# Expert biases read in place by a register instead of from a tile's weight copy

### What does this kernel compute?

```python
x = x + gnn(layernorm(x), adj, ...)      # x: (8, 1024, 128), adj: (8, 1024, 1024), fp32
x = x + ffn(layernorm(x), ...)

def gnn(x, adj, eps, W1, b1, rms_weight, W2, b2):
    agg = eps * x + einsum('bnm,bmd->bnd', adj, x)
    h = silu(rmsnorm(agg @ W1 + b1, rms_weight))          # hidden width 512
    return h @ W2 + b2

def ffn(x, Wg, bg, W1, b1, W2, b2):                       # 8 experts, the best 2 of each token
    topk_scores, topk_idx = top_k(x @ Wg.T + bg, 2)
    probs = softmax(topk_scores)
    for e in range(8):
        h = relu(x @ W1[e].T + b1[e])                     # 128 -> 512
        y = h @ W2[e].T + b2[e]                           # 512 -> 128
        out += combine[..., e:e+1] * y
```

### Which lines change?

The biases get an SBUF array of their own, `biases`, loaded once as before. A tile's copy holds W1 alone: 1,024 columns a partition instead of 1,156. ScalarE and VectorE read the expert's number of a tile into a register once a tile, and the relus and the bias addition address `biases` with it. The weights' copy of tile t keeps its wait for the first layer of tile t-4 and loses those for the relus and for `yb` of that tile.

```diff
-        expert_w = sb("expert_w", [P, E, WROW], FP32R)
-        W1e = expert_w[:, :, 0:2 * H].rearrange("p e (s h) -> p e s h", s=2)
-        biases = expert_w[:, :, 2 * H:WROW].bitcast(FP32)
-        wcur = [sb(f"wcur{i}", [P, WROW], FP32R)[:, :] for i in range(3)]
-        wcur += [sb("wcur3", [P, WROW], FP32R)[:, :]]
+        expert_w = sb("expert_w", [P, E, 2 * H], FP32R)
+        W1e = expert_w[:, :, :].rearrange("p e (s h) -> p e s h", s=2)
+        biases = sb("biases", [P, E, BROW])
+        wcur = [sb(f"wcur{i}", [P, 2 * H], FP32R)[:, :] for i in range(4)]
...
+        def expert_of(eng, t):
+            of, n = (early_table, t) if t < EARLY else (table, t - EARLY)
+            return eng.value_load(of[n:n + 1, 0:1], min_val=0, max_val=E - 1)
+
+        def biases_of(expert, cols):
+            return biases[:, bass.ds(expert, 1), cols].rearrange("p o w -> p (o w)")
...
             def load_weights(t, k, expert):
                 wait(sp, s_l1, 4 * (t - 3))
-                wait(sp, s_reluA, 2 * (t - 3))
-                wait(sp, s_reluD, 2 * (t - 3))
-                wait(sp, s_yb, t - 3)
                 sp.dma_start(wcur[k].bitcast(FP32),
...
@@ scalar
             def tile(t, k):
+                if t == EARLY + 1:
+                    act.wait_ge(s_table, 1)
+                if live(t, 1):
+                    expert = expert_of(act, t - 1)
...
-                                       bias=bcur[ku][:, CB1 + c:CB1 + c + 1]).then_inc(s_reluA, 1)
+                                       bias=biases_of(expert, slice(CB1 + c, CB1 + c + 1))).then_inc(s_reluA, 1)
@@ vector
             def tile(t, k):
+                expert_before = expert_now[0]
+                if t == EARLY + 1:
+                    dve.wait_ge(s_table, 1)
+                if live(t, 1):
+                    expert = expert_of(dve, t - 1)
+                    expert_now[0] = expert
...
-                                          bcur[ku][:, CB1 + c:CB1 + c + 1], 0.0,
+                                          biases_of(expert, slice(CB1 + c, CB1 + c + 1)), 0.0,
...
-                                      bcur[ku][:, None, CB2:CB2 + D].broadcast_to([P, J, D]), ALU.add).then_inc(s_yb, 1)
+                                      biases[:, bass.ds(expert_before, 1), CB2:CB2 + D].broadcast_to([P, J, D]),
+                                      ALU.add).then_inc(s_yb, 1)
```

More of the change, by code:

```diff
@@ L52, in build @@
     BROW = CB2 + D
-    WROW = 2 * H + BROW
     BIG = 3.0e38
@@ L187, in build @@
         assert 8 * J * ROW <= 3 * CH * D
-        W1cur = [w[:, 0:2 * H].rearrange("p (s h) -> p s h", s=2) for w in wcur]
-        bcur = [w[:, 2 * H:WROW].bitcast(FP32) for w in wcur]
+        W1cur = [w.rearrange("p (s h) -> p s h", s=2) for w in wcur]
         def bank(name):
@@ L601, in _ @@
             spare_bank = ps_t[1]
-            def expert_of(t):
-                of_, n = (early_table, t) if t < EARLY else (table, t - EARLY)
-                return pe.value_load(of_[n:n + 1, 0:1], min_val=0, max_val=E - 1)
             def of(w, expert):
@@ L619, in tile @@
                 if live(t, 2):
-                    expert = expert_of(t - 2)
+                    expert = expert_of(pe, t - 2)
                 if t >= 2 and live(t, 0):
@@ L802, in _ @@
             act.wait_ge(s_warm, 2)
+            act.wait_ge(s_early, 1)
+            act.wait_ge(s_fb, 16)
             def tile(t, k):
+                if t == EARLY + 1:
+                    act.wait_ge(s_table, 1)
+                if live(t, 1):
+                    expert = expert_of(act, t - 1)
                 if 5 <= t < 9:
@@ L1266, in _ @@
             ps_1 = [ps_agg[0], ps_h[0], ps_h[1], ps_agg[1]]
+            dve.wait_ge(s_early, 1)
+            dve.wait_ge(s_fb, 16)
+            expert_now = [None]
             def tile(t, k):
+                expert_before = expert_now[0]
[4 more added lines that the diff above has]
+                    expert_now[0] = expert
                 if 5 <= t < 9:
```

### Where does the old version spend its time?

One profiled execution on the slowest core, in us unless ns is written; L12 is line 12 of the kernel. 1 busy time (PEld: TensorE's weight loads), 2 busy tenths in 40 slices (PEclk: granted clock), 3 DMA queues, 4 the chain that ended last, 5 costly groups with the idle time before them and its releaser, 6 DMA issues.

```text
span 576.5 us, 13027 instructions
## 1 busy us (share of the span) xinstructions
PE 533.1 (92%) x3642; PEld 442.2 (77%) x3642; DVE 354.8 (62%) x1185; ACT 290.7 (50%) x779; POOL 409.8 (71%) x666
## 2 busy tenths in 40 slices
PE   1999999999999999999689999999999999999963
PEld 0477666677766777666589999999999999999930
DVE  2558596896968789578656556654444444444464
ACT  3355654556564563744465455455545455554401
POOL 5223778787887879868757677888878776676640
PEclk9999999999999999899989999999999999999997
DMA  8999244544325455131356566677777766676798
GB/s 363 343 385 381 75 150 158 180 174 154 123 114 176 179 178 176 51 157 34 133 185 235 198 230 235 237 280 266 252 271 256 261 239 243 239 256 242 239 412 366
DMA packets 40518, 127.17 MB, mean 221 GB/s; under 512 B 7775, under 2 KB 19808, under 8 KB 38272
## 3 DMA queue, kind: packets, MB, share of 16 engines
q1 hardware_dynamic: 31232, 108.88, 52.1%
q0 software_dynamic: 8640, 16.93, 8.8%
q10 hardware_dynamic: 576, 0.53, 0.3%
HBM read 61.19 MB, written 24.02 MB: 148 GB/s over the span
## 4 chain that ended last, share of the span: by engine, by line
PE 50%; POOL 18%; DMA 9%; issue 9%; ACT 4%; SPq 4%; DVE 3%; POOLq 0%; ACTq 0%; DVEq 0%
PE ps_y L663 12%; POOL slots L926 9%; PE ps_agg L555 6%; PE ps_y L533 5%; PE ps_g L663 5%; DMA adj_in<-slots 4%; POOL x_all L919 3%; PE ps_t L546 3%; PE ps_agg L633 2%; PE ps_agg L632 2%; PE ps_h L636 2%; PE ps_h L632 2%; PE ps_h L633 2%; PE ps_agg L636 2%; DMA expert_w<-parts 2%
## 5 line engine op out<-in xcount | busy, mean ns | idle before, releaser
L993 POOL DMA_INDIRECT parts<-adj_in x142 | 138.8, 978 | 59.8 <-ACT adj_in L832 38.1
L926 POOL DMA_INDIRECT slots<-rows,dest x128 | 132.0, 1032 | 24.3 <-issue 23.3
L555 PE MATMUL ps_agg<-adj_in,xn_both 128*128 128x512 f32 x256 | 128.1, 608 | 12.8 <-ACT xn_both L715 12.8
L832 ACT ACTIVATE adj_in<-adj_in,share 128x128 f32<-128x128 f32 x142 | 49.5, 395 | 117.9 <-issue 94.2
L663 PE MATMUL ps_y<-W2e,adj_in 128*128 x768 | 93.8, 275 | 0.0
L663 PEld LDWEIGHTS ps_y<-W2e,adj_in 128*128 128x128 f32 x768 | 89.7, 192 | 0.0
L1234 DVE TENSOR_TENSOR xe_split<-ps_t,xe_split 128x256 fp32r<-128x256 f32 x71 | 30.0, 423 | 69.7 <-ACT xe_split L787 67.2
L555 PEld LDWEIGHTS ps_agg<-adj_in,xn_both 128*128 128x128 f32 x256 | 45.0, 194 | 36.0 <-issue 33.2
L533 PEld LDWEIGHTS ps_y<-consts,siluT 128*128 128x128 f32 x480 | 57.0, 192 | 7.4 <-issue 7.4
L724 ACT ACTIVATE hn<-hb 128x512 f32<-128x512 f32 x64 | 39.7, 621 | 42.8 <-DVE hb L1059 42.7
L533 PE MATMUL ps_y<-consts,siluT 128*128 128x128 f32 x480 | 58.9, 277 | 0.0
(11 more groups left out here) (194 smaller groups left out, 1125.5 us busy)
## 6 DMA issues: line engine op xcount, KB each, us to landing
wcur<-expert_w SPq DMA_DIRECT2D x71, 578.0 KB
adj_in<-in_adjT SPq DMA_DIRECT2D x16, 2048.0 KB, 8.8
adj_in<-slots SPq DMA_DIRECT2D x71, 130.0 KB
expert_w<-parts SPq DMA_DIRECT2D x8, 512.0 KB, 10.3
out<-x_all SPq DMA_DIRECT2D x8, 512.0 KB, 6.7
x_all<-in_x SPq DMA_DIRECT2D x1, 3072.0 KB, 22.6
parts<-adj_in POOLq DMA_INDIRECT x142
expert_w<-in_F1T SPq DMA_DIRECT2D x1, 2048.0 KB, 19.4
```

Of the source, the lines that this page charges most:

```text
L555: ins = pe.matmul(ps_agg[par][:, :], xn[b % 2][:, m, :], adj_in[par][:, m, :], start=(m == 0), stop=(m == TPB - 1))
L832: ins = act.activation(ye[ku][:, j, :], yb[ku % 2][:, j, :], ACT.Copy, scale=share[ku][:, j:j + 1])
L926: pool.indirect_dma_start(out=slots, out_offset=bass.IndirectOffsetOnAxis(ap=dest[q % 2][:, c, j:j + 1], axis=0), in_=rows[q % 2][:, c, j, ...
L993: pool.indirect_dma_start(out=parts, out_offset=bass.IndirectOffsetOnAxis(ap=goes[u % 8][:, j, :], axis=0), in_=ye[ku][:, j, :], in_offset ...
```

### How fast was the old version?

| what | value |
|---|---|
| time, median of 3 runs (lowest, highest) | 580.68 us (579.52, 583.72) |
| the profiled execution's time, its span | 578.57 us, 576.5 us |
| TensorE busy, whole span | 533.1 us (92%) |
| VectorE, ScalarE, GpSimd busy | 354.8, 290.7, 409.8 us |
| granted TensorE clock, mean | 0.985 |
| copy of a tile's weights and biases | 71 times, 578.0 KB each |
| copy of a tile's rows | 71 times, 130.0 KB each |
| TensorE's weight load for the transposes waiting for the rows' copy, 380 to 540 us | 3.5 us in 5 waits, longest 1.3 |
| two issues of the weights' copy one after the other on SyncE's queue, on the chain of waits | start at 405.88 and 408.71 us |

### Faster or slower?

The kernel now needs 1.2% less time.

| | before | the change | ratio, 95% interval |
|---|---|---|---|
| first measurement, median | 580.1 us | 572.32 us | 0.988 (0.9839 to 0.9921) |
| the change measured again, beside before | 579.41 us | 572.08 us | 0.9868 (0.9838 to 0.9899) |
| profiled execution, its span | 578.57, 576.5 us | 572.89, 570.8 us | |

The change makes the kernel 1.2 to 1.3% faster. One of the four executions behind the first median, 775.7 us at a granted clock of 0.66, was a slow one; the median of the other three is 571.75 us. The change was profiled twice, and its second profile has a span of 569.8 us. Three marks on the timeline divide a span: the first and the last bias addition of the second layer (`yb` of tile 0 and of tile 70, VectorE's line 1293 before and 1308 after) and the end. All numbers are starts or differences in us.

A forecast was written before the change was run, and what follows sets the result against it. The prediction took TensorE to bound the second part, with reachable idle time only where rows come late: 580.68 - 2.7 (late rows) - 0.4 (near the last tile) + 0.1 (register loads) = 577.7 us, between 573.5 and 582.5.

The forecast's parts named there:

- start value: The time of the kernel before from which the forecast subtracted its gains, 580.68 us.
- register loads: One load a tile on ScalarE and VectorE, forecast to fit into their idle time except about 0.1 us at the last tile.
- late rows: TensorE's idle time in two stretches of the second part, at most 3.0 us, of which 2.7 us was counted as gain.
- 0.4 near the last tile: A similar short hold of TensorE near the last tile, counted as 0.4 us of gain.
- 1.46 us of slack: From the relu emptying the second bank (453.33) to TensorE's next write there (454.79): delay that fits before TensorE notices.
- The sum ended at the last tile: The forecast's terms went as far as the last tile; no gain was counted for the stretch behind it.
- The smaller copy: A tile's narrower weight copy takes traffic from a path said not to bound; given no gain.
- The strongest rival: Loads and address arithmetic of 1.6 us exceed the slack on 71 tiles, 10 us, giving about 587.5 us; slower chance 0.12.

### Why was the prediction right and wrong?

Forecast were 577.7 us, between 573.5 and 582.5; measured were 572.3 and again 572.1 us. The forecast gain was 3.0 us from a start of 580.68, the measured one 7.3 to 7.8 us; 0.6 to 1.9 us of the miss lie in the start value, since the kernel before had medians of 580.1, 579.4 and 578.8 us later on. The main cause of the outcome: taking the waits for the relus and for `yb` (VectorE's addition of the second layer's bias to a tile) off the tile's weight copy lets SyncE's queue run further ahead, which helps the tiles and, unforeseen, the loads behind them. The rows of tile 30 were issued 20.3 us before that tile's `yb` where the kernel before had 14.1, those of tile 70 15.9 us where it had 10.7, so one to two tiles of 3.43 us. With only these waits put back the kernel took 581.2 us instead of 572.1. That is 9 to 11 us for the waits in a kernel with the register loads (1.0049 against 0.9868 as ratios to the kernel before, timed at different times); against the kernel before, which has no such loads, 7.3 us are left.

- **TensorE bounds the tiles, and its idle time there is due to late rows behind the queue's waits: right, a little small.** The forecast counted 2.7 us for the stretch from 360 to 450 us and 0.4 near the last tile. In a kernel with the change but without register loads the stretch from the first to the last `yb` fell by 4.55 us, from 252.16 to 247.61: 3.7 in tiles 0 to 35, 0.84 in the rest. After the change no wait of TensorE for the rows' copy is left in the profile. The forecast saw the queue one tile further ahead; it was one and a half to nearly two.
- **The register loads cost 0.1 us in all, because 1.46 us of slack absorb them: wrong, the term was 3.0 to 3.4 us.** With both engines reading one fixed expert's biases, without load and without address arithmetic, the kernel took 569.3 us. The slack, from the end of a relu that empties a PSUM bank to TensorE's next write there, was read from one undisturbed tile at 451 us (in the first bank of that tile it is 1.41 us, from 452.94 to 454.35). In such tiles, those behind tile 35, the loads delay ScalarE's copy of the transposed rows by 0.06 to 0.80 us and cost TensorE nothing: the 35 tiles take 118.31 us with and without them. But tiles 0 to 35 carry the last group's softmax, norms, table and tail work too. The chain of waits of the changed kernel shows a tile in which ScalarE fills an expert's tail (start, length, what; line 837 is `ye`, 358 the tail's register load, 359 its DMA, 348 the new load, 823 the relu, 630 TensorE's next first layer):

```profile
404.67 0.40 ACT adj_in L837
405.08 0.29 ACTq L358
405.37 0.27 issue
405.64 0.15 ACTq L358
406.00 0.35 ACTq L359
406.38 0.37 ACTq L348
406.78 0.15 ACTq L348
407.48 0.45 ACT adj_in L823
407.93 0.14 issue
408.06 0.36 PE ps_agg L630
```

  This view leaves out the shortest pieces; the copy of the transposed rows (line 785) between the load and the relu stands on the timeline:

```profile
407.08 0.38 ACT L785 ACTIVATE xe_split<-ps_t 128x256 fp32r<-128x256 f32 x1 [1.71 <-issue]
```

  It began 1.71 us after `ye` ended (405.37 to 407.08). There are four tiles of this sort: the distance was 1.07 to 1.71 us in the two profiles of the change, 0.46 to 0.76 us before it and 0.65 to 1.24 us without the new loads. The relu that follows came late, and TensorE waited for it. Of TensorE's waits for ScalarE and VectorE the two profiles show 2.2 and 1.0 us in all, the kernel without loads none, so for a part of the 3 us the trace does not show the place. With the waits put back the loads made the kernel 2.4 us slower than before by the medians, 5.0 us by one profile between the first and the last `yb`; that they get there through `yb` and the queue is argued, not shown.
- **The sum ended at the last tile: this was the step that failed.** It treated the queue's lead as worth only what it does for the rows. But the same queue goes on, in program order, to the 8 MB of loads behind the last tile, and that stretch is bound by DMA (share 1.03, 410 GB/s). The lead moved the start of the first 4 MB of them (the low parts of the results; the high parts follow) from 9.4 to 14.8 us ahead of the last `yb`, into a stretch where the DMA engines were 0.45 busy. The tail shrank from 27.2 us to 23.5 and 24.1. With these loads alone held back to 9.5 us it was 25.9 us; with the waits removed only for the last 15 tiles it was 23.9. So the earlier low loads are shown to carry about 2 of the 3.1 to 3.7 us, by one profile each. That the rest comes from the earlier high loads is argued from the timeline, not shown. The term for the tail was nothing in the forecast and measured 3.1 to 3.7 us.
- **The smaller copy was given nothing: right within about 2 us.** With the old width the kernel took 574.1 us, ratio 0.9905 against 0.9868 with overlapping intervals, and the tiles took no longer.
- **The strongest rival**, 10 us lost because the loads exceed the slack in every tile, did not happen: tiles 35 to 70 run at the same 118.31 us with and without loads. Its form was wrong too, since the loads hurt in the tiles with other work, not evenly.
- **Two misses partly cancelled.** The loads cost 3 us more than forecast, and the late rows gave 1.5 us more. With the tail as before the time would have been about 575 to 576 us, an estimate (572.1 + 3.1 and 572.3 + 3.7): inside the range, but only because these two stand against each other and the start value was high.

Added up from the profiles: -4.55 (rows in time, from the kernel without loads), +3.4 (register loads and their addressing), -3.7 (tail), -0.9 (the part before the first `yb`) gives -5.7 us, the difference of the two spans, 576.5 and 570.8. The 0.9 us are not explained. Over all eight profiles the first `yb` came between 295.05 and 297.46 us, and the later of these two belongs to a kernel with the change's first part but for one small load, so they are taken for scatter. The difference of the medians, 7.3 to 7.8 us, is larger than that of these spans also because the profile of the kernel before caught an execution below its medians (578.57 us against 578.8 to 580.1) and the first one of the change one above (572.89 against 572.3).

### What carries over to other kernels?

When a wait is taken from an in-order queue, follow that queue to its last instruction: where the stretch behind the loop is bound by what the queue issues, its lead can be worth nearly as much there as in the loop (here 3.1 to 3.7 us against 4.6). Read the slack for a new small instruction in the fullest tiles of the loop, not in an undisturbed one, and where it stands beside other register loads add them in series. A removed wait and the cost of removing it can be priced apart by putting the wait back alone and by fixing the register to a constant. Take the marks of a stage from more than one profile: executions of one kernel scattered over up to 6 us here.

### What was not expected of the hardware?

The price of one register load of an expert's number varied. In tiles without other work it delayed ScalarE's next copy by 0.05 to 0.07 us in the kernel with the waits put back (28 tiles behind tile 35), but by 0.06 to 0.80 us in the same tiles of the two profiles of the change; why is not known. On the chains of waits a load took 0.51 us (401.97 to 402.48) and, behind a DMA issue, 0.55 us (406.38 to 406.93) on ScalarE, and on VectorE 0.39 us (377.68 to 378.07) after the change and 1.06 us (310.59 to 311.65) with the waits put back. In that kernel one on ScalarE took 1.63 us (545.36 to 546.99), while the queue issued the loads of the results. The Trainium skill (DMA: Bandwidth & Descriptors, Latency and other measured facts) gives about 0.6 us as the floor of a `tensor_load`; if the register load here is that instruction, the chains show it below that floor as well as above.

Eight DMA issues that take SyncE 5.7 us from first to last in the kernel before (539.88 to 545.58) took 6.5 us in the change (532.56 to 539.08), with one of 1.85 us; with the waits put back they took 4.5 us (544.05 to 548.59). What sets this is not known.
